# Extra products on TensorE that nothing reads, in four feed-forward fronts, one bias stretch and one attention

### What is the reference?

```python
# every feed-forward layer: xn = layernorm(x)
logits = xn @ wg                       # router, layers 0, 1, 2 (8 experts)
gates  = softmax / top-k of logits
# layer 1: every expert on every token, plus the gated output bias
y = sum_e gates[:, e] * (gelu(xn @ w_in[e] + b_in[e]) @ w_out[e] + b_out[e])
# layer 2 (the third), attention
q = xn @ Wq + bq; k = ctx @ Wk + bk; v = ctx @ Wv + bv
x = x + softmax(q @ k.T / sqrt(128)) @ v
```

### What was edited?

A helper issues products of the identity with `first` into a bank that nothing reads. Two of 512 columns go into each of the eight steps of every front, one of 512 columns into each of the nine bias steps of layer 1, and three of 512 at the start of the third layer's attention with one of 308 columns in each of its nine steps. Nothing is removed or moved.

```diff
+        def keep_busy(pe, place, count, columns=BANK):
+
+            for _ in range(count):
+                pe.matmul(bank[place][:, 0:columns], ident[:, :], first[:, 0:columns], start=True, stop=True)
+
@@ attn2_pe
             pe.wait_ge(loads.l2, 16 * 5)
+            keep_busy(pe, 7, 3)
 
             def step(n, u):
@@
                     ins.then_inc(s.s_ps, 1)
+                keep_busy(pe, 7, 1, 308)
                 if within(n, 1, NG + 1):
                     pe.wait_ge(s.v_sb, n)
                     pe.wait_ge(s.pt_sb, n)
@@ front_pe
             def front(n, u):
+                keep_busy(pe, 4, 1)
                 if within(n, 0, NG - 1):
                     turn(n + 1, 1 - u)
+                keep_busy(pe, 4, 1)
                 if f.ranks:
                     pe.wait_ge(s.xt_sb, n + 1)
```

### What does the profiler show before the change?

One profiled execution on the slowest core, in us unless ns is written; L12 is line 12 of the kernel. 1 busy time (PEld: TensorE's weight loads), 2 busy tenths in 40 slices (PEclk: granted clock), 3 DMA queues, 4 the chain that ended last, 5 costly groups with the idle time before them and its releaser, 6 DMA issues.

```text
span 1609.1 us, 26695 instructions
## 1 busy us (share of the span) xinstructions
PE 1296.7 (81%) x7807; PEld 1033.0 (64%) x7808; DVE 868.6 (54%) x2396; ACT 700.6 (44%) x1677; POOL 408.4 (25%) x577
## 2 busy tenths in 40 slices
PE   7999952629997999999996899887319994787488
PEld 6999851416776999999986566555206662565346
DVE  4888765310103777777776376657402323776543
ACT  4666621214443666666662234343103332666331
POOL 1111025770003333333312000022250004665200
PEclk9999956558998999999996599977559996999679
DMA  8200010122321000000004000000021110000001
GB/s 204 86 0 0 0 40 26 40 102 83 108 85 30 14 12 11 13 13 11 11 4 164 0 9 7 3 1 24 11 90 53 41 41 23 16 15 7 1 14 39
DMA packets 56611, 58.56 MB, mean 36 GB/s; under 512 B 12673, under 2 KB 46513, under 8 KB 55409
## 3 DMA queue, kind: packets, MB, share of 16 engines
q1 hardware_dynamic: 50411, 45.26, 9.3%
q0 software_dynamic: 6144, 12.60, 2.7%
HBM read 35.98 MB, written 21.86 MB: 36 GB/s over the span
## 4 chain that ended last, share of the span: by engine, by line
PE 65%; DVE 12%; POOL 8%; issue 6%; ACT 4%; DMA 2%; DVEq 1%; POOLq 1%; SPq 0%; ACTq 0%
PE banks L375 13%; PE banks L483 7%; PE banks L498 6%; POOL slots_x L1674 5%; PE banks L1495 5%; PE banks L1956 4%; PE banks L1838 4%; PE banks L1848 4%; PE banks L1503 4%; PE banks L524 3%; PE banks L510 3%; PE banks L1974 2%; PE banks L1352 2%; ACT sb_raw L1141 1%; DVE sb_X L2087 1%
## 5 line engine op out<-in xcount | busy, mean ns | idle before, releaser
L375 PE MATMUL banks<-sb_ctxT,sb_fold 96*128 (+1 forms) x1536 | 250.3, 299 | 9.6 <-POOLq L285 9.0
L375 PEld LDWEIGHTS banks<-sb_ctxT,sb_fold 96*128 96x128 f32 x1536 | 217.0, 194 | 10.7 <-POOLq L285 9.2
L483 PE MATMUL banks<-sb_work 128*128 128x128 f32 x960 | 136.0, 278 | 2.0 <-issue 1.8
L317 POOL TENSOR_TENSOR sb_ve<-sb_mv,sb_epss 128x1 f32<-128x1 f32 (+1 forms) x104 | 20.6, 198 | 453.3 <-DVE sb_mv L312 453.3
L579 ACT COPY sb_work<-banks 128x256 f32<-128x256 f32 (+1 forms) x160 | 78.2, 489 | 106.2 <-PE banks L510 103.5
L483 PEld LDWEIGHTS banks<-sb_work 128*128 128x128 f32 x960 | 119.9, 191 | 4.8 <-issue 2.1
L1503 PEld LDWEIGHTS banks<-sb_w,sb_hid 128*128 128x128 f32 x704 | 88.7, 192 | 40.3 <-issue 26.3
L1674 POOL DMA_INDIRECT slots_x<-sb_xall,sb_raw x96 | 93.2, 970 | 82.5 <-DVE sb_raw L1753 29.4
L1495 PE MATMUL banks<-sb_xall,sb_w 128*128 (+1 forms) x224 | 111.5, 617 | 2.1 <-DVE sb_X L2060 1.2
L2087 DVE SCALAR_TENSOR_TENSOR sb_X<-banks,sb_gates,sb_X 128x128 f32 (+1 forms) x256 | 82.4, 349 | 43.7 <-PE banks L1503 29.2
L674 DVE TENSOR_REDUCE sb_top<-banks 128x6 f32<-128x462 f32 (+1 forms) x160 | 85.7, 535 | 35.1 <-PE banks L498 35.0
(11 more groups left out here) (247 smaller groups left out, 2701.6 us busy)
## 6 DMA issues: line engine op xcount, KB each, us to landing
slots_x<-sb_w SPq DMA_DIRECT2D x4, 1024.0 KB, 13.5
sb_w<-in_L_w SPq DMA_DIRECT2D x16, 256.0 KB, 3.1
sb_score<-slots_x SPq DMA_DIRECT2D x16, 256.0 KB, 2.7
slots_y<-sb_silu SPq DMA_DIRECT2D x16, 256.0 KB, 2.3
sb_raw<-in_L_w SPq DMA_DIRECT2D x1, 4096.0 KB, 14.2
sb_score<-slots_x SPq DMA_DIRECT2D x39, 64.0 KB, 1.8
slots_y<-sb_silu SPq DMA_DIRECT2D x39, 64.0 KB, 1.5
sb_fold<-in_L_w SPq DMA_DIRECT2D x1, 2048.0 KB, 19.0
```

Of the source, the lines that this page charges most:

```text
L375: ins = pe.matmul(dst[:, 2 * i * S2:2 * (i + 1) * S2], fold_w[:, (h + i) * P:(h + i + 1) * P], ctxT[:, ds(first_seq * S2, 2 * S2)], start= ...
L483: ins = pe.matmul(bank[7][:, 0:D], probsT[:, i * P:(i + 1) * P], vals[:, i * P:(i + 1) * P], start=(i == 0), stop=(i == a.wide // P - 1))
```

### How long did it take before?

| what | value |
|---|---|
| median of 3 runs | 1609.6 us (1609.59 to 1611.69) |
| profiled execution: own time, span | 1611.05 us, 1609.1 us |
| mean granted TensorE clock | 0.864 of full |
| PE / DVE / ACT / POOL busy | 81% / 54% / 44% / 25% of the span |
| layer 0 front: TensorE from, to; clock | 208.9 to 232.0 us; 0.50 |
| layer 1 front: TensorE from, to; clock | 855.5 to 878.4 us; 0.50 |
| layer 1 bias stretch, from, to; clock | 888.65 to 914.4 us; 0.50 |
| layer 1 experts: start, clock reaches full | 915.5 us, 920 to 922 us |
| third layer's attention, first to last product | 1045.4 to 1109.5 us; 0.50 to 1060, near 0.8 from 1068 to 1076, otherwise 1.00 up to 1108 |
| layer 2 front: TensorE from, to; clock | 1115.0 to 1138.2 us; 0.50 |
| layer 3 front: TensorE from, to; clock | 1521 to 1538 us; 0.50 |
| layer 3 feed-forward: first product, clock reaches full | 1538.9 us, 1544 to 1548 us |

### Faster or slower?

Run time stayed within half a per cent, up by 0.44%.

| | before | changed |
|---|---|---|
| median, 10 runs each | 1609.59 us (1606.53 to 1613.77) | 1618.33 us (1612.08 to 1622.17) |
| ratio | | 1.0044, 95% interval 1.0025 to 1.0063 |
| profiled execution: own time, span | 1611.05, 1609.1 us | 1612.08, 1610.1 us |
| mean granted clock of it | 0.864 | 0.905 |

The changed kernel is slower by 0.44%, about 7 us, though TensorE runs at a higher clock. Its profiled execution is the shortest of the ten, 6 us under the median, so the trace shows the parts of the cost rather than their sum.

The account below looks back on a forecast made before the run. It took TensorE as nearly always busy at clock 0.50 in the fronts and bias stretch, so added products pay only by raising the clock; 15 - 1.5 - 3 - 6 = about +5 gave 1614.5 us, range 1602 to 1631 us.

Parts of the forecast that it names:

- each front ends some 5 us later: Three router fronts: clock rises in the second step, first step about 5.9 us, later ones about 3.0; +15 us for three.
- layer 3: -1.5: Layer 3's front: three products cost about 1 us, the feed-forward starts at full clock and saves about 2.6 us.
- I count -3: Layer 1's bias stretch: clock rising after two steps saves 3 to 4 us, plus 2 at the experts' start; counted -3.
- The doubt beside it: Bias stretch: the clock may not rise, and then the nine added products cost 15 us.
- a stretch that stays low: Bias stretch whose clock does not rise: the whole kernel at about 1630 us.
- attention: -6: Third layer's attention: first two steps, 9.1 us each against 6.8 later, and one losing 1.3, gain from added products; -6 us.

### Why was the prediction right in direction, and why its nearness in size was partly luck?

What was forecast: 1614.5 us, 5 us slower, from +15 for three router fronts, -1.5 for layer 3, -3 for the bias stretch and -6 for the third layer's attention. What came: 7 us slower by the ratio of 1.0044 (4 to 10 us by its interval, 1.0025 to 1.0063), median 1618.33 us. The direction and the mechanism were right. That the size came near is partly luck, since two terms missed in opposite directions and about 4 us of the cost are in no term. Two executions of the changed kernel were traced, one of 1612.08 us (the first trace below) and one of 1618.44 us (the second).

**The main cause is TensorE's own load in the fronts with a router.** Before, a front step had 2.46 us of transposes and router products at a granted clock of 0.50. The added products, two of 512 columns, brought the clock to full, and the old work of a step fell to 0.44 + 0.79 = 1.23 us. But they take 1.82 us themselves at the full clock, so a step became 3.05 us of TensorE work without a gap, and the logits of the last group, for which the chain on VectorE waits, came later: the three fronts took 2.8, 3.2 and 3.9 us more in the first trace. With the products in these fronts alone the kernel was slower by 0.52% (0.40 to 0.65), over 8 us. With them everywhere else it was faster by 0.38% (0.20 to 0.57). With one product a step instead of two, and all the rest of the change kept, it was faster than before by 0.98% (0.82 to 1.13), at 1597.61 us: there VectorE was busy 3.7 to 3.85 of every 4 us at the full clock in layer 0's front, so a product fitted in beside it.

**The step "each front ends some 5 us later": right in its mechanism, its size too big.** The 3.0 us of a later step was 3.05. The first step was forecast at 5.9 us, with the clock rising in the second; in layer 0's front it took 3.9 us (210.82 to 214.72), since the clock rose within it, and in the nine router fronts of three traces 3.9 to 5.5 us. The 5 us don't follow from the forecast's own figures either: one step of 5.9 and seven of 3.0 us are 26.9 us against 23.1 before, which is 3.8 us a front and 11 for three. +15 was 9.9 in the first trace, 10.6 in the second, and in the kernel with these products alone 10.7 in its trace and 8.4 by its ratio. That the clock is lost again before the next product held: full until about 240 us, 0.50 when that product came at 244.16.

**The step "layer 3: -1.5": right.** The front became 1.7 us longer and the feed-forward behind it 3.0 us shorter, because its first products took 10.30 us instead of 13.54.

**The step "I count -3" for the bias stretch: missed.** The doubt beside it, that the clock may not rise, was the part that mattered. In two executions of the changed kernel the clock rose 4 us and 18 us into the stretch, which took 23.9 and 30.4 us against 26.9 before. With the bias products alone the ratio is 0.9995 (0.9983 to 1.0007), so 3 us of gain lies just outside the interval's lower end (2.7 us) and the term is about zero; taking them out of the change moved its ratio from 1.0044 to 1.0039, inside the intervals. They made the times less even: twelve of them are 12 us wide, and the 18 of the kernel before beside them 6. The forecast put a stretch that stays low at about 1630 us; by its own terms (+15, -1.5, +15, -6) it is 1632 us, outside the stated range. No trace shows such a stretch: in both traces of the changed kernel the clock rose.

**The step "attention: -6", its first steps and one later step no longer at the low clock: right.** The stretch is 4.8 and 6.6 us shorter in two traces of the changed kernel, and between 5.3 and 6.6 us in the traces of its three variants that kept these products. No variant had them alone.

**The sum.** With the measured terms it is 9.9 - 1.3 + 0 - 5.7 = +3, where +7 was measured. The rest, about 4 us, is open. In the second trace, whose time (1618.44 us) is that of a median execution, the stretches do add up to +6.3 us, with +3.5 from a bias stretch in which the clock rose late. But the kernel without the bias products is 6.3 us slower than before (ratio 1.0039) all the same, so a late clock there can't be the whole of it. The ratio with the products in the router fronts alone (1.0052) and that with them everywhere else (0.9962) add to 1.0014 and not to 1.0044; their intervals, added, reach from 0.9983 to 1.0045, so this may be scatter. Also, the step from one product to two in the router fronts cost 1.4% of the whole, 23 us, of which the longer fronts are 12 to 13 us in the traces, and a bias stretch with a late clock another 7 where it occurred. The changed kernel's 22 times come mostly in two groups, seven at 1611.5 to 1613.1 us and thirteen at 1618.4 to 1622.9, with two between. Without the bias products two of seven lie near 1612 and five at 1617.3 to 1619.5, with no lower granted clock in the long ones. The six times with the router fronts' products alone are all at 1618 to 1623. What adds some 6 us without the bias products wasn't traced, and its cause stays open.

The granted clock rose 4 us into the bias stretch in one execution and 18 us into it in another. In the kernel before, TensorE was busy 4.00 of 4.00 us there from 892 to 900 and 3.95 in each of the two stretches up to 908, and the clock stayed at 0.50. The Trainium skill (TensorE: Matmul & The Clock Gate, "What's actually happening") says that the low clock is the default, that activity releases it, and that the moment varies between runs of one kernel. The traces agree that the moment varies; that stretch of the kernel before, busy and still at the low clock, differs from what the skill says of activity.

### What carries over to other kernels?

In this kernel the products that only keep the clock up had to fit into the gap between TensorE's own work at the full clock and the engine that paces the step. Here that gap, 2.5 us of VectorE (statistics 0.86 + 0.38, normalising 1.08, logits 0.19 us) less 1.23 us, holds one 512-column product (0.86 to 0.96 us) and not two, and the second turned a kernel 1.0% faster into one 0.4% slower. How much the first one brings is less sure. With one product a step in the router fronts the ratio was 0.9902, with none there and all the rest kept 0.9962, which is 10 us apart, but their traces (1598.80 and 1601.24 us) differ by 2.5 us only, in the fronts: 90.7 against 93.2 us. The other 7 us or so are not accounted for. Test each place by itself: of the places of this change the three router fronts lost 8 us, the bias steps gave nothing, and the rest gained.

### What did the runs show of the hardware that was not expected?

In the bias stretch of the kernel before, TensorE worked on products with 8 rows or 8 columns, busy 23.6 of the 26 us from 888 to 914, and the granted clock was 0.50 all the way. With one 128x128 by 512-column product a step among them it came to full, but after 4 us in one execution and 18 us in another.

In layer 0's front, by contrast, two such products a step brought it up within the first step (from 210.8 to about 213 us), and it then stayed full for some 4 us after the last product: TensorE is idle from 235.64 us, and the stretch from 236 to 240 us is at 0.99. In the kernel with these products in the router fronts alone the same front's first step took 5.5 us instead of 3.9, and the clock of its stretch from 212 to 216 us was 0.63.
